# Preparing the dynamic-filter convolution by channel quarters, with shifted copies fetched by DMA

## The diff under test

Image slots are split by channels instead of pixels: a slot holds the 128 channels of a quarter with all pixels, so statistics, mean, variance, scale and logits run for each quarter by itself. Quarters go through the five slots as a ring: quarter `4*b+q` takes slot `(4*b+q) % 5`. `gather` works by quarters on 128 columns at a time, and the transposed weights go back into `z` instead of a separate `e_t`. In the preparation (and for the first four later steps, `n < WIDE`) one DMA brings all four shifted copies of the conv rows, 128 partitions at once; the later steps keep ScalarE and VectorE for the copies. The rim is added on all 128 partitions after the copies, in two operations. The table of pieces is new; conv steps in the preparation go from 24 to 18, in forward from 13 to 18, in mix from 27 to 28.

```diff
-PERIOD, SPAN = 16, 26
+PERIOD, SPAN, LAST_SOONER = 16, 38, 7
-CONV_AT = (1, 11, 12, 13, 14, 15)
-LAST_CONV_AT = (16, 18, 20, 21, 23, 24, 25)
+CONV_AT = (7, 11, 13, 14)
+LAST_CONV_AT = (17, 23, 24, 25, 26, 27, 28, 29, 30, 31)
-PE_AT = {0: ["mean"], 1: ["var"], 2: ["logits0"], 3: ["logits1"], 4: ["logits2"], 5: ["logits3", "rims", "logit_bias"],
-         7: ["peer_max", "eturn0", "eturn1"], 8: ["gather0", "eturn2"], 9: ["gather1", "eturn3"], 10: ["gather2"],
-         11: ["gather3", "total"], 12: ["taps"], 13: ["conv0"], 17: ["ln_mean"], 19: ["ln_var"], 22: ["conv1"],
-         25: ["bias_fold"]}
+PE_AT = {2: ["mean0"], 4: ["var0"], 7: ["mean1"], 8: ["var1", "logits0"], 9: ["mean2"], 10: ["logits1"], 11: ["var2"],
+         12: ["mean3", "logits2"], 13: ["var3"], 15: ["logits3", "logit_bias", "rims"], 17: ["peer_max"],
+         18: ["eturn0", "eturn1", "eturn2", "eturn3", "total"], 19: ["gather0"], 20: ["gather1"], 21: ["gather2"],
+         22: ["gather3"], 23: ["taps"], 24: ["conv0"], 26: ["ln_mean"], 28: ["ln_var"], 32: ["conv1"], 39: ["bias_fold"]}
...
-PLACES = [("var", 0), ("rows", 0, 4), ("rows", 0, 11), ("columns", 0, 1), ("columns", 0, 6), ("pair", 1), ("pair", 1), ("mean", 1),
-          ("var", 1), ("rows", 1, 7), ("columns", 1, 2), ("columns", 1, 7), ("after", 1)]
+PLACES = [("pair", 0), ("pair", 0), ("pair", 0), ("mean", 0), ("var", 0), ("rows", 0, 4), ("rows", 0, 11),
+          ("columns", 0, 1), ("columns", 0, 6), ("pair", 1), ("pair", 1), ("pair", 1), ("mean", 1), ("var", 1), ("rows", 1, 7),
+          ("columns", 1, 2), ("columns", 1, 7), ("after", 1)]
+WIDE = EARLY + XR
...
     def load(self, sp, n):
         if n >= XR:
             sp.wait_ge(self.step_done, n - XR + 1)
-        src = self.x_steps[ORDER[n]].rearrange("p (q w) -> p q w", q=PAIRQ)
-        sp.dma_start(self.xs[0:QP, n % XR], src).then_inc(self.xs_in[n % XR], 16)
+        src = self.x_steps[ORDER[n]]
+        if n < WIDE:
+            src = bass.AP(src.tensor, src.offset, [[1, COPIES], [PAIRQ * ERUN, QP], [1, XRUN]])
+            dst = self.xs[:, n % XR].rearrange("p q w -> p (q w)")[:, 0:XRUN]
+        else:
+            dst = self.xs[0:QP, n % XR].rearrange("p q w -> p (q w)")
+        sp.dma_start(dst, src).then_inc(self.xs_in[n % XR], 16)
...
-            pe.wait_ge(self.shifted, n + 1)
+            pe.wait_ge(self.rimmed, RIM_OPS * (n + 1))
...
-            def next_image(b, m):
-                act.wait_ge(pe_step["taps"], TURNS * b + CHUNK * (m + 1))
-                if b + 1 < IMGS:
-                    load_x(act, b + 1, 1 + m)
+            def next_image(b, q):
+                act.wait_ge(pe_step["taps"], T * b + q + 1)
+                b_in, q_in = divmod(T * b + q + XSLOTS, T)
+                if b_in < IMGS:
+                    load_x(act, b_in, q_in)
...
-            def gather(b, r):
-                pe.wait_ge(act_eturn, 4 * b + r + 1)
-                for k in range(CHUNK):
-                    pe.wait_ge(s_turn, TURNS * b + CHUNK * r + k + 1)
-                    for h in range(2):
-                        ins = mm(taps_ps[TK * h:TK * h + TK, :], e_t[:, r % 2, P * k + TK * h:P * k + TK * (h + 1)],
-                                 x[:, visits(b)[r], k, h].rearrange("p c n -> p (c n)"),
-                                 start=r == 0 and k == 0, stop=r == 3 and k == CHUNK - 1)
+            def gather(b, q):
+                pe.wait_ge(act_eturn, T * (b + 1))
+                pe.wait_ge(s_turn, TURNS * b + QCG * (q + 1))
+                for k in range(TURNS):
+                    for h in range(2):
+                        ins = mm(taps_ps[TK * h:TK * h + TK, P * q:P * (q + 1)], z[:, k, TK * h:TK * (h + 1)],
+                                 x[:, slot_of(b, q), :, h, k, :], start=k == 0, stop=k == TURNS - 1)
```

More of the change, by code:

```diff
@@ L62 @@
 BR = 3
+PIECE = 4096
 XR, WR, ST = 4, 4, 3
-RIM_OPS = 3
-EDGE = 2 * KBLK + 2
+RIM_OPS = 2
+SIDES = 4
+EDGE = SIDES * KBLK + 2
+XRUN = PAIRQ * ERUN - COPIES + 1
 TK = 64
@@ L97, in order_steps @@
     order, slots, group = [], [], None
-    for s in range(READY[-1] + 1):
+    for s in range(READY[-1] + 2):
         free = s - START[-1] in LAST_CONV_AT if s >= START[-1] + PERIOD else s % PERIOD in CONV_AT
@@ L257, in rims @@
+        pool.wait_ge(self.xs_in[n % XR], 16 * (n // XR + 1))
+        if n >= WIDE:
+            pool.wait_ge(self.shifted, n - WIDE + 1)
+        pool.wait_ge(self.edged, 2 * n + 1)
+        rows = self.xs[:, n % XR].rearrange("p q (k w) -> p q k w", w=WB)[:, :, ::KBLK - 1, 2:WO - 2]
         self.nc.gpsimd.tensor_tensor(
-            rows, rows, self.edge[0:QP, :, 2 * KBLK:].unsqueeze(3).broadcast_to([QP, PAIRQ, 2, WO - 1]), ALU.add
-        ).then_inc(self.rimmed, 1)
-        sides = cells[:, :, :, 1:WO + 2:WO]
+            rows, rows, self.edge_rows[:].unsqueeze(3).broadcast_to([P, PAIRQ, 2, WO - 4]), ALU.add).then_inc(self.rimmed, 1)
@@ L476, in prepare, with slot_of, wait_x, load_x @@
         NCONST, NDENSE = 16 * len(loads), 16 * len(dense_loads)
[L478 to L485, removed]
-        block = ctx.enter_context(nc.Block())
[L489 to L499, removed]
+        def slot_of(b, q):
+            return (T * b + q) % XSLOTS
+        def wait_x(eng, b, q):
+            eng.wait_ge(x_in[slot_of(b, q)], 16 * ((T * b + q) // XSLOTS + 1))
+        def load_x(eng, b, q):
+            eng.dma_start(xt[:, slot_of(b, q)], x_pix[b, q], max_dma_last_dim=PIECE).then_inc(x_in[slot_of(b, q)], 16)
+        block = ctx.enter_context(nc.Block())
+        def pieces_at(s, table, pieces):
+            found = []
+            for b in range(IMGS):
+                for at, names in sorted(table.items()):
+                    if START[b] + (LAST_AT.get(at, at) if b == IMGS - 1 else at) == s:
+                        found += [(pieces[name], b) for name in names]
+            return found
+        def known_steps(s, since):
+            return next((i for i, k in enumerate(ORDER) if since[STEPS[k][0]] > s), NSTEP) - 1
         @block.sync
@@ L519, in next_bands, with image_in @@
                 conv.upto("bands", min(last, (done + 1) // GSTEPS + BR - 1), lambda g: conv.load_bands(sp, g))
[L521 to L528, removed]
+            def image_in(i):
+                if i // 2:
+                    sp.wait_ge(pe_step["taps"], T * (IMGS - 1) + 1)
+                else:
+                    sp.wait_ge(pe_step["taps"], T * (IMGS - 1))
+                spectral.load_image(sp, conv, i)
             pieces = {"band_out": band_out, "bands_in": bands_in}
-            for i in range(IMGS - 1):
-                pieces[f"spectral{i}"] = lambda b, i=i: in_last(b, i)
             def step(n, work):
@@ L541, in step @@
                 next_bands(done[0])
[L543 to L546, removed]
+            for q in range(T):
+                load_x(sp, 0, q)
+            load_x(sp, 1, 0)
             sp.wait_ge(bandw_clear, 1)
@@ L585, in band_fill @@
                                             turn_mask[:, q // TPAIRS:q // TPAIRS + 1], None, ALU.mult).then_inc(p_bias_sel, 1)
-            def step(n, work):
-                for piece, b in work:
+            done = -1
+            for s, n in enumerate(SLOT_STEP):
+                done = done if n is None else n
+                for piece, b in pieces_at(s, POOL_AT, {"band_fill": band_fill}):
                     piece(b)
-            schedule(step, {"band_fill": band_fill}, POOL_AT, ("expand", EXPAND_AHEAD, ahead))
+                conv.upto("rim", min(done + XR, known_steps(s, RIMMED)), lambda m: conv.rims(pool, m))
+                conv.upto("expand", min(done + EXPAND_AHEAD, known_steps(s, READY)), lambda m: conv.expand(pool, m))
         @block.scalar
@@ L663, in conv1 @@
                                          scale=rstds[:, b % 2, t:t + 1], accum_out=fsum[:, t:t + 1]).then_inc(act_conv1, 1)
-            pieces = {"root": take_root, "exp": exponent, "peer_exp": peer_exp, "ln_root": ln_root, "early_image": early_image,
+            pieces = {"exp": exponent, "peer_exp": peer_exp, "ln_root": ln_root,
                       "normalise": normalise, "taps": taps, "conv0": conv0, "conv1": conv1}
-            for r in range(4):
-                pieces[f"eturn{r}"] = lambda b, r=r: eturn(b, r)
-            for m in range(3):
-                pieces[f"image{m}"] = lambda b, m=m: next_image(b, m)
-            def step(n, work):
-                for piece, b in work:
+            for q in range(T):
+                pieces[f"eturn{q}"] = lambda b, q=q: eturn(b, q)
+                pieces[f"image{q}"] = lambda b, q=q: next_image(b, q)
+                pieces[f"root{q}"] = lambda b, q=q: take_root(b, q)
+            wait_x(act, 0, T - 1)
+            for dst, src in dense_loads:
+                act.dma_start(dst[:], src).then_inc(dense_in, 16)
+            for s, n in enumerate(SLOT_STEP):
+                for piece, b in pieces_at(s, ACT_AT, pieces):
                     piece(b)
@@ L676, in step @@
                     conv.evacuate(act, n)
```

(116 more changed lines are left out.)

262 lines of the change are left out of this document (116 added, 146 removed).

## What the kernel has to compute

```python
def layer0(x, K_w, K_b, conv0_w, conv0_b, ln_w, ln_b, conv1_w, conv1_b):   # x (16, 512, 64, 64) after _gn
    query = x.reshape(b, c, hw)
    key = einsum('bchw,oc->bohw', x, K_w) + K_b              # 49 logits per pixel
    key = softmax(key.reshape(b, 49, hw).transpose(0, 2, 1), axis=1)     # over the pixels
    filters = einsum('bcn,bnk->bck', query, key)             # one 7x7 filter per image and channel
    filters = conv1(relu(layernorm(conv0(filters))))         # 512x512 matrices over the channels
    return depthwise_conv(x, filters, pad=3)
x = x + layer0(_gn(x), ...)                                  # _gn: 32 groups of 16 channels
# layer 1
x_ft = fft2(_gn(x))
out = ifft2(einsum over 64 channels of x_ft[:, :64] with weights1 and x_ft[:, -64:] with weights2)
x = x + real(out)
```

## Where the time went without the edit

| what | value |
|---|---|
| time, median of 3 | 898.85 us (896.49 to 908.49) |
| profiled execution | 912.6 us, span of its slowest core 910.7 us |
| busy over the span | PE 602.2, DVE 394.4, ACT 329.5, POOL 257.1 us |
| loads of `xs` (copies of conv rows) | 64 of 315 KB, 6.2 us from issue to landing |
| loads of `xt` with image quarters | 16 of 2048 KB, 14.2 us (ACT queue), 18.2 us (SP queue) |
| conv products in the first 440 us | 768 matmul records, 70.6 us busy |
| copies of `xs` in the first 440 us | ACT 26 x 2285 ns and 14 x 2278 ns; DVE 11 x 1926 ns |
| `batch_norm_stats` and 32x32 transposes on DVE | 84.8 us and 73.0 us for four images |

### Profiler output for the unedited kernel

The page is one execution under the profiler, slowest core; times in us unless marked ns, Lnnn a source line. Parts: engine busy times, 40 slices in busy tenths (PEclk is TensorE's granted clock), DMA queues, the critical chain, the costliest instruction groups (busy, mean ns, idle before and its releaser), DMA issues. The chain is left out here.

```text
span 910.7 us, 21076 instructions; the slowest of 8 cores (887.9 to 910.7 us)
## 1 busy us (share of the span) xinstructions
PE 602.2 (66%) x9250; PEld 373.3 (41%) x9250; DVE 394.4 (43%) x756; ACT 329.5 (36%) x425; POOL 257.1 (28%) x430
## 2 busy tenths in 40 slices
PE   0188499459985996774284683567755677567645
PEld 0043454234643372452163462434433444345535
DVE  3748858434853271461421613233322324342217
ACT  0101104684246124763275472134433433334100
POOL 4000002640222023773543634133153314440000
PEclk9998588668675766665598695777877878979778
DMA  9844606941393528634649557999999989988658
GB/s 282 267 112 154 217 1 139 297 132 28 62 297 94 97 43 243 204 116 94 111 141 233 140 174 219 297 262 306 303 298 304 285 270 319 317 276 300 263 121 278
DMA packets 86484, 184.37 MB, mean 202 GB/s; under 512 B 48568, under 2 KB 66744, under 8 KB 77048
## 3 DMA queue, kind: packets, MB, share of 16 engines
q1 hardware_dynamic: 77032, 83.32, 34.6%
q10 hardware_dynamic: 9360, 99.70, 33.6%
HBM read 152.32 MB, written 30.68 MB: 201 GB/s over the span
## 5 line engine op out<-in xcount | busy, mean ns | idle before, releaser
L328 PE MATMUL conv_ps<-xs,ws 128*32 128x256 f32 x2048 | 174.7, 496 | 43.5 <-DMA ident<-in_ident 12.6
L285 ACT COPY xs<-xs 32x2512 f32<-32x2512 f32 x64 | 146.4, 2287 | 71.7 <-POOL xs L261 62.8
L304 DVE COPY xs<-xs 64x2504 f32<-64x2504 f32 x50 | 80.3, 1608 | 208.8 <-ACT xs L285 208.7
L328 PEld LDWEIGHTS conv_ps<-xs,ws 128*32 128x32 f32 x2048 | 75.3, 137 | 130.2 <-issue 74.7
L1460 PE MATMUL m_ps<-xt,xr 128*32 128x64 f32 x4224 | 80.2, 235 | 46.6 <-issue 44.3
L276 POOL TENSOR_TENSOR ws<-bands,ch_mask 128x256 f32<-128x256 f32 x128 | 86.9, 695 | 71.0 <-DMA bands<-band 71.0
L1460 PEld LDWEIGHTS m_ps<-xt,xr 128*32 128x32 f32 x4224 | 72.8, 120 | 59.3 <-issue 57.0
L706 DVE BATCH_NORM_STATS2 stats<-xt 128x6 f32<-128x256 f32 x256 | 84.8, 410 | 24.2 <-DMA xt<-in_x_pix 24.2
L253 POOL COPY xs<-rim 32x144 f32<-32x144 f32 x64 | 26.1, 408 | 239.6 <-DMA xs<-in_x_steps 239.4
L794 DVE STREAM_TRANSPOSE xt<-xt 128x1024 f32<-128x1024 f32 x64 | 73.0, 1206 | 0.0
L923 PE MATMUL z_ps<-xt,kws 32*64 32x512 f32 x1024 | 67.2, 679 | 4.3 <-DVE kws L748 4.3
(11 more groups left out here) (132 smaller groups left out, 675.2 us busy)
## 6 DMA issues: line engine op xcount, KB each, us to landing
xt<-in_wts ACTq DMA_DIRECT2D x31, 2048.0 KB, 12.3
xt<-in_x_pix ACTq DMA_DIRECT2D x11, 2048.0 KB, 14.2
xs<-in_x_steps SPq DMA_DIRECT2D x64, 315.0 KB, 6.2
y_rest<-stage SPq DMA_DIRECT2D x48, 256.0 KB, 5.7
xt<-in_x_pix SPq DMA_DIRECT2D x5, 2048.0 KB, 18.2
bands<-band SPq DMA_DIRECT2D x16, 512.0 KB, 14.0
spec<-xh SPq DMA_DIRECT2D x2, 2112.0 KB, 11.1
y_blk<-stage SPq DMA_DIRECT2D x16, 256.0 KB, 3.3
```

Of the source, the lines that this page charges most:

```text
L285: self.nc.scalar.copy(self.xs[QP:2 * QP, n % XR, :, 0:ERUN - 1], self.xs[0:QP, n % XR, :, 1:ERUN]).then_inc(self.copied, 1)
L304: self.nc.vector.tensor_copy(self.xs[2 * QP:4 * QP, n % XR, :, 0:ERUN - 2], self.xs[0:2 * QP, n % XR, :, 2:ERUN]).then_inc(self.shifted, 1)
L328: ins = self.nc.tensor.matmul(self.ps[n % 2][QP * q:QP * (q + 1), part], lhs, rhs, start=s == 0, stop=s == 1)
```

## Measured

New time over old: 1.2208, so slower.

The changed kernel takes 1101.5 us (median of 4 runs, 1099.9 to 1105.6) against 903.1 us for the kernel before in the same session: a ratio of 1.2208, 95% interval 1.2103 to 1.2313. It is 22% slower. In some executions the cores of one die show a granted clock of 0.72 to 0.74 instead of about 0.79 and take longer; two of the four runs of each of the last two experiments are such, and the other two are compared there.

The account below looks back on a forecast made before the run. It took the preparation as keeping TensorE busy 82.6 of 100 us (DMA 0.42) and mix as bound by DMA (0.97); -12 - 30 + 7 + 5 = -30 us gave about 869 us, range 845 to 896 us.

Parts of the forecast that it names:

- 12 us less at the start: Preparation, first image: three quarters of 16.8 us of logits run while the last quarter arrives, about 12 us less.
- 30 us less over three images: Preparation's steady period: two conv steps leave (7 us) and idle TensorE time shrinks (3 us), 30 us over three.
- 7 us more in forward: Forward: of five added conv steps three fall into its opening wait of 22.8 us, two cost some 7 us.
- 5 us more for `gather`: Preparation's gather in 128-column products: same columns, four times the weight loads; 3 us an image at worst, 5 in all.
- the strongest danger: Preparation: shifted copies add 21 MB, about 70 us of DMA; if quarters are delayed, about 915 us; slower by over 2%: 0.13.
- Mix keeps its length: Mix is bound by DMA at a share of 0.97 and was expected to keep its length.

Follow-up runs that it names:

- the last two experiments: Changed kernel with one DMA for each copy and the first image's first two quarters' statistics early, ratio 1.0575; then also forward's opening reordered, ratio 1.041.

## Looking back

### Why the prediction was wrong

The prediction summed 12 us less at the start, 30 us less over three images, 7 us more in forward and 5 us more for `gather`: 869 us (845 to 896), faster with a chance of 0.64. The kernel takes 1101.5 us, 22% more than the kernel before.

**The main cause: the load of the four shifted copies runs on 4 of the 16 DMA engines.** Its source has an outermost dimension of 4, one entry for each copy. In a stretch of 17 us in which little else moves (455 to 472 us), the DMA share is 0.25, the rate 85 GB/s, and four packets are in flight for 96% of the time, while mix reaches a share of 1 and over 300 GB/s. With each load issued as four DMAs of 32 rows, the same bytes and the same shifts, the kernel took 958.7 us: the ratio to the kernel before fell from 1.221 to 1.062, which is 72% of the loss. Four DMAs that cut the columns and keep the outermost dimension of 4 took 1063.5 us; one DMA without the shift took 1104.8 us. So neither the additional 21 MB nor the misaligned starts is the cause, and the number of DMAs (or their shorter rows) accounts for 38 us at most. The Trainium skill, page "DMA: Bandwidth & Descriptors", section "Rules for kernel authors", says that an access pattern's slowest dimension sets the number of engines, and that an outermost dimension below 16 confines the whole transfer to at most as many engines; the share of 0.25 agrees.

**The step that failed** is the price of these loads. The prediction named them as the strongest danger, with a chance of 0.13 for a slower kernel, but took 288 GB/s, the rate of mix, for them: 21 MB, about 70 us of DMA time, with 915 us at worst. At 85 GB/s one load of 1258.5 KB takes 15 us and 22 of them take some 330 us (an estimate: 1.29 MB / 85 GB/s x 22). A rate read from one kind of transfer was carried to another shape. It also looked for the harm on the image quarters that can be fetched only after a gather, with some 10 us more for each image. The last two images did come 102.5 us apart instead of 91.3 us, but, as far as the trace shows, not in that way, so the nearness of that number was luck: the quarters fetched in this way (ACT queue) landed in 14.4 us at the median, 14.2 us before, while TensorE waited 8 to 16 us ahead of single conv steps. The harm lay on the conv steps themselves, which behind the last image's taps came 13 to 16 us apart with TensorE busy 3.6 us in each, and on the stores behind them in the same queue (21.7 us instead of 3.5 us to land).

The other terms can be judged where each copy has its own DMA. Moments of TensorE on each profile's slowest core, in us (taps: the product that sums an image's filters; bias fold: the last product of its preparation):

| kernel | first image's logits end | last image's taps | its bias fold | forward's first mean | end |
|---|---|---|---|---|---|
| before | 60.2 | 365.6 | 416.3 | 449.0 | 910.7 |
| changed | 75.8 | 429.5 | 561.9 | 638.1 | 1099.2 |
| one DMA for each copy | 78.7 | 360.1 | 444.7 | 488.6 | 957.1 |
| copies by ScalarE and VectorE | 77.5 | 370.1 | 437.9 | 477.7 | 945.2 |

From column to column the kernel with one DMA for each copy has 18.5 us more, 24.0 less, 33.9 more, 11.2 more and 6.8 more than the kernel before: 46.4 us in all.

- *12 us less at the start, by quarters.* Wrong: 16 to 19 us more. VectorE's wait for the constants was put ahead of all statistics, so that it starts at 35.0 us and not at 10.8 us, and then does the quarters' statistics and small operations one after another. This is in the kernels, though not in the part of the diff shown; the prediction passed over it. That an early start would shorten the kernel is not shown: with two quarters' statistics ahead of the wait the logits ended 6.5 us earlier, the last image's bias fold did not (445.0 against 444.7 us), and the ratio stayed the same within its interval.
- *30 us less over three periods, 5 us more for the gather.* Right in kind: with one DMA for each copy, the way from the first logits' end to the last image's taps took 281 us against 305 us before, 24 us less, near the 25 us of the two terms together. The parts were not measured: four conv steps fewer ran in this stretch (9, not 13), and a step took 2.9 us on average before (70.6 us for 24), not the 3.5 us of the prediction.
- *Conv steps in forward for 7 us, three of five in its opening wait of 22.8 us.* Wrong. With one DMA for each copy the three steps run after that wait, not in it: 26.1 us idle, 8.2 us of steps, 8.9 us of waiting for VectorE's statistics, which stood behind a copy for a later step. With the steps put ahead of the wait for forward's constants and the statistics ahead of that copy (first statistics early in both) the kernel took 942.9 us against 951.4 us without, 8.5 us less; the steps still came after 26 us of idle time.
- *Not counted at all:* between the last image's taps and its bias fold 84.6 us pass with one DMA for each copy, against 50.7 us before. 27.8 us of it TensorE waits for rows whose load SyncE issues only after the third image's band stores, which alone keep it for 20.7 us (2.5 us before). Where ScalarE and VectorE make the copies, so that SyncE's queue has a quarter of these bytes, the same stores take 2.5 us and no such wait is there: it seems to come from the loads of the copies and not from the quarters. This is read from the timelines and was not tested.
- *Mix keeps its length.* Right: from forward's first mean to the end, mix included, 461.7 us before and 461.1 us in the changed kernel (468.5 us with one DMA for each copy).

So the quarter preparation by itself, with its table, costs 5% (ratio 1.051 with the copies made by ScalarE and VectorE). With one DMA for each copy the whole change costs 6% (1.062), or 4% (1.041) when, besides, the first statistics were taken ahead of the constants and forward's opening was reordered. The rest of the 22% is the shape of one DMA.

### What to carry to other kernels

Before a transfer is priced, read its outermost dimension on both sides: one that several windows of the same rows share (`[[1, 4], [row, 32], [1, run]]`) counts 4, and a rate measured on transfers of another shape (288 GB/s in mix) didn't hold for it (85 GB/s). A DMA share that stays near a quarter while everybody waits for DMA was the sign of it in this profile, and one DMA for each window took back 72% of the loss. And when work is moved into a hole, see which wait the hole ends with: what is put behind that wait fills nothing.

### What the runs showed of the hardware

Loads of 1258.5 KB with an outermost dimension of 4 kept the DMA share at 0.25, with four packets in flight for 96% of the time, and moved 85 GB/s (455 to 472 us); as four DMAs of 32 rows, each copy landed in 6.9 us at the median. Stores of 256 KB behind them in the same queue landed in 21.7 us instead of 3.5 us. Shifts of 4, 8 and 12 bytes in the source made no difference (1104.8 against 1101.5 us). While TensorE waited between conv steps its granted clock was 0.50 (486 to 493 us), the level of 1.2 GHz, and a step took 3.64 us; where a step stood among other matmuls at a granted clock of 1.00 (229.6 to 231.5 us, 2.4 GHz), it took 1.94 us. So a starved TensorE also did its own work more slowly.
